# Batch in two halves, and a quarter of the steps with the batch on the partitions

**Trace summary.** The page is one execution under the profiler, slowest core; times in us unless marked ns, Lnnn a source line. Parts: engine busy times, 40 slices in busy tenths (PEclk is TensorE's granted clock), DMA queues, the critical chain, the costliest instruction groups (busy, mean ns, idle before and its releaser), DMA issues.

```text
span 249.4 us, 3164 instructions
## 1 busy us (share of the span) xinstructions
PE 236.1 (95%) x1224; PEld 84.9 (34%) x1224; DVE 168.3 (68%) x172; ACT 17.7 (7%) x28; POOL 108.8 (44%) x118
## 2 busy tenths in 40 slices
PE   6296899999999999999999999999999998999996
PEld 6031333333333333333333333333333323333441
DVE  0566437778777778878788787778788798860121
ACT  2001000000000000000001000000100200001212
POOL 5787777777777777777777710000000000000000
PEclk9679799999999999999999999999999999999999
DMA  3696311131413131413131402020208300000000
GB/s 76 147 258 177 140 26 28 26 109 30 110 26 113 26 110 29 110 26 110 29 111 27 109 14 84 3 84 7 80 0 303 121 0 0 1 3 0 0 0 0
DMA packets 8766, 16.56 MB, mean 66 GB/s; under 512 B 2881, under 2 KB 3521, under 8 KB 8752
## 3 DMA queue, kind: packets, MB, share of 16 engines
q1 hardware_dynamic: 5168, 12.69, 15.8%
q0 software_dynamic: 3584, 3.68, 8.6%
HBM read 16.36 MB, written 0.00 MB: 66 GB/s over the span
## 4 chain that ended last, share of the span: by engine, by line
PE 85%; DMA 8%; DVE 2%; issue 2%; SPq 2%; ACT 0%; DVEq 0%
PE ps L411 45%; PE ps L424 23%; DMA emb<-in_tbl 8%; PE ps L381 4%; PE ps L393 3%; PE ps L471 3%; PE ps L451 3%; PE ps L478 3%; DVE prod L333 1%; SPq L237 1%; PE ps L484 1%; PE ps L463 0%; DVE dense_w L357 0%; DVE dense_x L357 0%; SPq L233 0%
## 5 line engine op out<-in xcount | busy, mean ns | idle before, releaser
L333 DVE TENSOR_TENSOR prod<-ps,et 128x1024 f32<-128x1024 f32 x128 | 148.3, 1218 | 38.0 <-PE ps L411 37.8
L279 POOL DMA_INDIRECT emb<-in_tbl,ids_sb x112 | 108.1, 966 | 35.3 <-issue 33.8
L411 PE MATMUL ps<-et,kw 64*128 64x512 f32 x512 | 121.8, 607 | 0.4 <-DVE prod L333 0.4
L411 PEld LDWEIGHTS ps<-et,kw 64*128 64x128 f32 x512 | 45.2, 186 | 69.3 <-issue 69.3
L424 PE MATMUL ps<-prod,sel 128*32 128x512 f32 x512 | 61.6, 598 | 0.8 <-DVE prod L333 0.8
L381 PE MATMUL ps<-et,emb 125*64 125x512 f32 x68 | 21.6, 690 | 8.4 <-DMA emb<-in_tbl 8.4
L424 PEld LDWEIGHTS ps<-prod,sel 128*32 128x32 f32 x512 | 13.4, 109 | 44.2 <-issue 25.2
L343 DVE TENSOR_SCALAR et<-pij,row_of 125x512 f32<-125x512 int32 x34 | 14.8, 497 | 18.4 <-PE ps L381 11.2
L292 ACT ACTIVATE et<-ps 128x512 f32<-128x512 f32 x16 | 9.6, 598 | 155.0 <-PE ps L393 131.2
L381 PEld LDWEIGHTS ps<-et,emb 125*64 125x64 f32 x68 | 6.8, 160 | 21.2 <-DMA emb<-in_tbl 11.4
L393 PEld LDWEIGHTS ps<-ident,emb 128*128 128x128 f32 x56 | 5.9, 140 | 10.9 <-issue 9.4
(11 more groups left out here) (24 smaller groups left out, 19.1 us busy)
## 6 DMA issues: line engine op xcount, KB each, us to landing
kw<-in_k_chunks SPq DMA_DIRECT2D x16, 512.0 KB, 3.6
emb<-in_tbl,ids_sb POOLq DMA_INDIRECT x112, 2.4
w_sb<-in_w SPq DMA_DIRECT2D x2, 512.0 KB, 6.5
pij<-in_ids_t SPq DMA_DIRECT2D x2, 500.0 KB
emb<-in_tbl SPq DMA_DIRECT2D x3, 250.0 KB
w_sb<-in_w_t SPq DMA_DIRECT2D x1, 512.0 KB, 4.3
emb<-in_tbl SPq DMA_DIRECT2D x1, 312.5 KB
w1d_raw<-in_w_dense SPq DMA_DIRECT2D x1, 256.0 KB, 6.4
```

The source lines that it names most:

```text
L279: pool.indirect_dma_start(emb[:, bt, f * D:(f + 1) * D], None, tables[f], bass.IndirectOffsetOnAxis(ids_sb[:, f, bt:bt + 1].bitcast(U32), ...
L333: nc.vector.tensor_tensor(prod[:, k % PROD_SLOTS, :, :], t_banks(k), p_i, ALU.mult).then_inc(prod_ready, 1)
L411: last = nc.tensor.matmul(t_banks(k)[:, jj, :], kw[own, c, at * P:(at + 1) * P], et[own, places[jj], :], start=True, stop=True)
```

**Starting point.**

| | before |
|---|---|
| device time, median of 3 | 250.61 us (250.52 to 251.17) |
| the profiled execution's device time | 251.21 us |
| its span | 249.4 us |
| TensorE busy | 236.1 us (95%) |
| DVE busy | 168.3 us (68%) |
| POOL busy | 108.8 us (44%) |
| ScalarE busy | 17.7 us (7%) |
| one-hot lookup matmuls (L381) | 21.6 us busy |
| contractions (L411) | 121.8 us busy, 512 instructions |
| pair sums (L424) | 61.6 us busy, 512 instructions |
| products (L333) | 148.3 us busy, 128 instructions |

**Reference program.**

```python
rows, cols = np.triu_indices(32, k=1)
p = feat_emb[:, rows, :]
q = feat_emb[:, cols, :]
pij = jnp.einsum('bpe,dpe,bpd->bp', p, kernel, q)
z = pij @ W.T + b
h = jnp.concatenate([z, dense_ctx], axis=1)
h = jnp.maximum(h @ W_top1 + b_top1, 0.0)
h = jnp.maximum(h @ W_top2 + b_top2, 0.0)
y = h @ W_top3
```

**Patch.** The batch is worked off in two halves of 256 samples, each with all its gathers, steps and linear layers; half 0's linear layers stand between steps of half 1 and take slots of the same ring. The one-hot lookups are gone: all 16 couples are gathered, 4 gathers a couple and half. A step of kind "pair", "singles" or "diags" does two joins at 256 columns each, which makes four contractions instead of two, and the product still has 1,024 elements a partition. A step of kind "rows" (16 of the 64 steps of a half) takes 128 samples as the stationary side and the matrices as the moving one, 512 columns for four joins and one field; DVE multiplies with the untransposed `emb` and then reduces each 64 values along the row, in place of the selector matmuls. These row sums are transposed once in each half. The diff, cut to its core:

```diff
@@ -23,71 +27,116 @@
 DENSE = 16
 H1 = 512
 H2 = 256
...
+ROW_BLOCKS = ((6, 0), (8, 0), (9, 1), (11, 0), (12, 0), (13, 1), (14, 2), (15, 0))
+ROW_SLOTS = 2
...
+def half_steps():
+    steps, at = [], 0
+    for a in range(QUADS):
+        for n in range(4 * a, 4 * a + 4):
+            for b in range(a):
+                if (n, b) in ROW_BLOCKS:
+                    steps += [("rows", n, 4 * b, at, bt) for bt in range(HBT)]
+                else:
+                    steps += [("pair", n, 4 * b + 2 * part, at + 2 * part, 0) for part in range(2)]
+                at += 4
+            if n % 4 >= 2:
+                steps.append(("pair", n, 4 * a, at, 0))
+                at += 2
+        steps += [("singles", 4 * a + 3, 4 * a, at, 0), ("diags", 4 * a + 3, 4 * a, at + 2, 0)]
+        at += 4
+    return steps
...
+SUMMED = [i for i, s in enumerate(STEPS) if s[0] != "rows"]
+BY_ROWS = [i for i, s in enumerate(STEPS) if s[0] == "rows"]
...
+    first = {}
+    for i, (kind, n, m, at, bt) in enumerate(STEPS):
+        for c in ((n,) if kind in ("pair", "rows") and n >= 4 else range(n + 1)):
+            first.setdefault(c, i)
+    plan = []
+    after = {}
+    def due(step, *item):
+        after.setdefault(step, []).append(item)
+    for h in range(HALVES):
+        base = h * N_STEPS
+        for b in range(SUMS):
+            end = base + SUMMED[SUM_STEPS * (b + 1) - 1]
+            if h < HALVES - 1 or b < SUMS - 1:
+                due(end + SUM_LAG, "sums", h, b)
+        due(min(base + BY_ROWS[-1] + 3, HALVES * N_STEPS - 1), "rows_out", h)
+        if h < HALVES - 1:
+            end = base + N_STEPS - 1 + SUM_LAG
+            due(end + 1, "z_early", h)
+            due(end + 1, "z_late", h)
+            due(end + 3, "h1", h, 0)
+            due(end + 4, "h1", h, 1)
+            due(end + 6, "h2", h)
+            due(end + 8, "y", h)
+    for h in range(HALVES):
+        for i in range(N_STEPS):
+            plan += [("couple", h, c) for c in range(COUPLES) if max(first[c] - (1 if c < 8 else 2), 0) == i]
+            plan.append(("step", h, i))
+            plan += after.get(h * N_STEPS + i, [])
+    last = HALVES - 1
+    plan += [("z_early", last), ("sums", last, SUMS - 1), ("z_late", last), ("h1", last, 0), ("h1", last, 1),
+             ("h2", last), ("y", last)]
+    return plan
+PLAN = make_plan()
+SLOT_USES = [item for item in PLAN if item[0] in ("step", "z_early", "h1", "h2", "y")]
+TP_USES = [item for item in PLAN if item[0] in ("couple", "rows_out")]
...
+def groups_of(step):
+    kind, n, m, at, bt = step
+    if kind == "pair":
+        return [(m, n), (m + 1, n)]
+    if kind == "rows":
+        return [(m + x, n) for x in range(4)]
+    return [(m, m + 1), (m + 2, m + 3)]
...
+        def banks(*use):
+            s = SLOT_USES.index(use) % T_SLOTS
             return ps[:, 2 * s:2 * s + 2, :]
...
+            for h in range(HALVES):
+                for c in range(COUPLES):
+                    for bt in range(h * HBT, (h + 1) * HBT):
+                        for f in (2 * c, 2 * c + 1):
+                            pool.indirect_dma_start(
+                                emb[:, bt, f * D:(f + 1) * D], None, tables[f],
+                                bass.IndirectOffsetOnAxis(ids_sb[:, f, bt:bt + 1].bitcast(U32), 0),
+                            ).then_inc(gathered[h][c], 16)
...
+            def multiply(h, i):
+                kind, n, m, at, bt = STEPS[i]
+                s = h * N_STEPS + i
+                t = banks("step", h, i)
+                dve.wait_ge(t_ready, s + 1)
+                if kind == "rows":
+                    r = h * len(BY_ROWS) + BY_ROWS.index(i)
+                    if r >= ROW_SLOTS:
+                        dve.wait_ge(rows_reduced, r - ROW_SLOTS + 1)
+                    e = emb[:, h * HBT + bt, 2 * m * D:2 * (m + 4) * D].unsqueeze(1).broadcast_to([P, 2, 8 * D])
+                    nc.vector.tensor_tensor(row_prod[:, r % ROW_SLOTS, :, :], t, e, ALU.mult).then_inc(prod_ready, 1)
+                    return
+                a = h * len(SUMMED) + SUMMED.index(i)
+                if a >= PROD_SLOTS:
+                    dve.wait_ge(pairs_summed, (a - PROD_SLOTS) // SUM_STEPS + 1)
+                if kind == "diags":
+                    e = et[:, m:m + 4, cols(h)].rearrange("p (g j) b -> p j g b", j=2)
+                else:
+                    pick = slice(m, m + 2) if kind == "pair" else slice(m, m + 3, 2)
+                    e = et[:, pick, cols(h)].unsqueeze(1).broadcast_to([P, 2, 2, HB])
+                nc.vector.tensor_tensor(prod[:, a % PROD_SLOTS, :, :].rearrange("p j (g b) -> p j g b", b=HB),
+                                        t.rearrange("p j (g b) -> p j g b", b=HB), e, ALU.mult).then_inc(prod_ready, 1)
+            def reduce_rows(h, i):
+                s = h * N_STEPS + i
+                r = h * len(BY_ROWS) + BY_ROWS.index(i)
+                beta, bt = divmod(BY_ROWS.index(i), HBT)
+                dve.wait_ge(prod_ready, s + 1)
+                nc.vector.tensor_reduce(row_sums[:, h * HBT + bt, 16 * beta:16 * (beta + 1)],
+                                        row_prod[:, r % ROW_SLOTS, :, :].rearrange("p j (x d) -> p (j x) d", d=D),
+                                        AXES.X, ALU.add).then_inc(rows_reduced, 1)
             nc.vector.memset(sel[:, :], 0.0).then_inc(sel_ready, 1)
...
+            before = None
+            for item in PLAN:
+                kind, h = item[:2]
+                if kind == "step":
+                    i = item[2]
+                    multiply(h, i)
+                    if before is not None:
+                        reduce_rows(*before)
...
+            def wait_slot(*use):
+                u = SLOT_USES.index(use)
+                if u < T_SLOTS:
+                    return
+                before = SLOT_USES[u - T_SLOTS]
+                if before[0] == "step":
+                    pe.wait_ge(prod_ready, before[1] * N_STEPS + before[2] + 1)
+                elif before[0] == "y":
+                    pe.wait_ge(y_ready, before[1] + 1)
+                else:
+                    ready = {"z_early": z_ready, "h1": h1_ready, "h2": h2_ready}[before[0]][before[1]]
+                    if before[0] == "h1":
+                        ready = ready[2 * before[2]:2 * before[2] + 2]
+                    for taken in ready:
+                        pe.wait_ge(taken, 1)
...
+            def transpose_couple(h, c):
+                u = TP_USES.index(("couple", h, c))
+                pe.wait_ge(gathered[h][c], 16 * 2 * HBT)
+                if u:
+                    pe.wait_ge(tp_taken, u)
+                for b in range(HBT):
+                    last = nc.tensor.transpose(ps[:, TP, b * P:(b + 1) * P],
+                                               emb[:, h * HBT + b, 2 * c * D:2 * (c + 1) * D], ident[:, :])
                 last.then_inc(transposed, 1)
-            def contract(k):
-                kind, m, n = STEPS[k]
-                if kind == "group":
-                    c, at = divmod(GROUP_STEP.index(k), CHUNK_GROUPS)
-                    places = (n, n)
+            def transpose_rows(h):
+                u = TP_USES.index(("rows_out", h))
+                pe.wait_ge(rows_reduced, (h + 1) * len(BY_ROWS))
+                pe.wait_ge(tp_taken, u)
+                for b in range(HBT):
+                    last = nc.tensor.transpose(ps[:, TP, b * P:(b + 1) * P], row_sums[:, h * HBT + b, :], ident[:, :])
+                last.then_inc(transposed, 1)
+            def contract(h, i):
+                step = STEPS[i]
+                kind, n, m, at, bt = step
+                groups = groups_of(step)
+                for c in range(at // 8, (at + len(groups) - 1) // 8 + 1):
+                    pe.wait_ge(chunk_loaded[c], 16)
+                pe.wait_ge(tp_taken, TP_USES.index(("couple", h, n)) + 1)
...
+                    for x, (m, n) in enumerate(groups):
+                        for jj in range(2):
+                            own = slice(jj * D, (jj + 1) * D)
+                            right = (m, n)[jj] if kind == "diags" else n
+                            last = nc.tensor.matmul(t[:, jj, x * HB:(x + 1) * HB],
+                                                    kw[own, (at + x) * P:(at + x + 1) * P],
+                                                    et[own, right, cols(h)], start=True, stop=True)
                 last.then_inc(t_ready, 1)
...
+            def sum_pairs(h, b):
+                done = SUM_STEPS * b
+                pe.wait_ge(prod_ready, h * N_STEPS + SUMMED[done + SUM_STEPS - 1] + 1)
+                f, within = divmod(done, FILL_STEPS)
+                fill_steps = min(FILL_STEPS, len(SUMMED) - f * FILL_STEPS)
+                if within == 0 and (h or f):
+                    pe.wait_ge(pij_ready, fill_taken(h, f - 1) if f else fill_taken(h - 1, FILLS - 1))
                 for x in range(2 * SUM_STEPS):
...
+                    a = h * len(SUMMED) + done + x // 2
```

(270 more changed lines are left out.)

244 lines of the change are left out of this document (50 added, 194 removed).

**Outcome.** New time over old: 1.079, so slower.

The kernel after takes 270.84 us (median, 269.16 to 272.51) against 250.89 us before in the same comparison: 1.079 times the time, 95% interval 1.075 to 1.084. The profiled execution after has a span of 269.0 us, against 249.4 us.

The account below looks back on a forecast made before the run. DVE was to set the loop's pace at 1.5 us a step: half 0 to about 122 us, half 1's 96 us and half 0's MLP less slack to 226, tail about 16: 242 us, 232 to 252 in 8 of 10.

Parts of the forecast that it names:

- Row steps move the pace from TensorE to DVE: In the loop, one row step in four costs DVE 1.43 us a step on average, TensorE 1.29, so DVE sets the pace.
- The loop then gains nothing by itself, at 1.5 us a step: In the loop, three PSUM slots can't fully even out row steps of 2.3 us of DVE each; 1.5 us a step taken.
- Step 11 of half 0 starts when couple 7 lands, near 42 us: In half 0, couple 7 is the 32nd gather, landed near 42 us; 53 steps follow it, to about 122 us.
- Half 0's linear layers find slack in half 1: 8 of 13 us exposed: In half 1's loop, half 0's MLP, some 13 us of TensorE, finds about 5 us of slack: to 226 us.
- Half 1's first 11 steps go at the loop's pace: In half 1, the gathers are in by then, so all 64 steps take 1.5 us each, 96 us.
- The tail falls from 28.1 to 16 us: At the end, the tail of 28.1 us for 512 columns halves in matmuls but not in fixed waits: about 16.
- Slower only if matmuls of 256 columns don't hide their weight loads: In the contractions, unhidden loads might add 0.2 us to each of 96 steps, giving about 260 us; slower had chance 0.10.

**Why the prediction was wrong.**

The forecast was faster, 242 us; the kernel became slower, 270.84 us. The main cause is the 32 row reductions on DVE. With them left out the changed kernel takes 243.6 us, with them 270.8. They cost 27.2 us, and the pair sums that they replace are worth far less: with the row steps undone and the two halves kept the kernel takes 251.5 us, the time of before within 1 us. So, undone in this order, from before to after: the halves, with the dropped one-hot lookups, +1 us, row steps without their reductions -7.9 us, reductions +27.2 us. The kernel without reductions ran once; the runs of the kernel after lie within 1.7 us of their median.

Point by point:

- *Row steps move the pace from TensorE to DVE.* Right, and so was the price: 1.1 us a reduction was estimated, 1.13 us from one start to the next was measured (189.06 to 190.18, 191.31 to 192.44), 1.21 us each by itself. DVE's work came to 1.44 us a step (76.5 us in 53 steps), for an estimate of 1.43. The Trainium skill (VectorE: DVE Perf Modes, The perf-mode tier table) says that `tensor_reduce` only exists in the slowest mode. The trace agrees: it takes 1.21 us for 1,024 float32 elements a partition, as long as the float32 product (1.22).
- *The loop then gains nothing by itself, at 1.5 us a step.* This is the step that failed. The loop did not stand still, it lost; the forecast's own 1.5 us a step against 1.4 before was a loss already, and too small: the 53 steps from a half's step 11 on took 1.61 and 1.55 us each. They took 85.5 and 82.3 us in the two halves; with the row steps undone, 77.9 and 77.5 us; without their reductions, 71.7 us in half 1. The mean of DVE was right, but only 0.07 us a step was added to it for DVE's waits. In fact a row step keeps DVE for 2.3 us while TensorE, three slots ahead at most, stands; and behind pair sums DVE still waits 0.8 to 2.8 us for TensorE. In half 1 these waits came to 5.8 us, 0.11 a step. In half 0 they came to 6.8 us, and DVE spent another 2.1 us on preparing the dense inputs. That three slots are too few to even this out is read from the timeline; no run varied their number.
- *Step 11 of half 0 starts when couple 7 lands, near 42 us.* Its product started at 49.1 us. Gathers go out every 1.25 us from 3.0 us on, so the 32nd, the last of couple 7, was issued at 41.8 us; half of all gathers took 2.4 us or more from there to landing, an estimate of about 44 for this one. TensorE was then at pair sums and took the couple up at 45.2, and the reductions of the first row block held DVE until 49.1 (start, us, engine, operation):

```profile
41.80 0.94 POOL L320 DMA_INDIRECT emb<-in_tbl,ids_sb  x1 [0.30 <-issue]
43.38 1.92 PE L511 MATMUL ps<-prod,sel 128*32 128x512 f32 x16
45.24 0.44 PE L463 MATMUL ps<-ident,emb 128*128 128x128 f32 x2
```

  With the row steps undone it was 47.8, so about 1.2 of the 7 us are the reductions'. The rest is the gathers' landing and the work queued on TensorE and DVE around it. The slow clock before 40 us (pair sums of 3.61 us for 1.92) may have added to that work; no run shows by how much.
- *Half 0's linear layers find slack in half 1: 8 of 13 us exposed.* Left out, they give back 14.8 us, 13.1 of them in the stretch where they stand. They stand behind steps 2 to 9 of half 1, whose first row block is steps 8 and 9; TensorE was short there and stayed busy without a gap for 35.3 us while DVE worked 15.5. The 5 us of slack had not been tied to the place where the layers stand. Moved behind later row steps they cost only 5.2 us less: the idle time there comes in pieces of 1 us, the layers in pieces of up to 4.6 us.
- *Half 1's first 11 steps go at the loop's pace.* The forecast took 1.5 us for every one of its 64 steps, 16.5 us for these. Without the layers they took 22.2 us. TensorE enters half 1 with no step ahead: DVE's last product of half 0 ended at 134.60 us, and the first contraction of half 1 started at 134.74. It also started at the 1.2 GHz level, and its 16 matmuls took 3.62 us for 2.00.
- *The tail falls from 28.1 to 16 us.* Nearly right: 16.8 us from the last product's end, 18.3 from the last contraction's. But the 10 us won there are less than the 13 to 15 us that the same layers cost in the loop. Half 0's head wins some 4 us more (19 products done at 60 us, 16 before, at 1.4 us each), and this about cancels out, as the 1 us measured for the halves says.
- *Slower only if matmuls of 256 columns don't hide their weight loads.* They do: 3.72 us for four steps against 3.70. The Trainium skill (TensorE: Matmul & The Clock Gate, The mechanism) has weight loads overlap matmuls in flight when they go to other rows of the array, and these alternate between two halves of 64 rows; the trace agrees. The kernel became slower by another way than the one named.

Where the 27 us between the forecast span of 242 and the measured 269.0 lie: head 7, half 0's 53 steps 5.5, half 1's layers 5, its first 11 steps 5.5, its other 53 steps 3, tail 1. No single term is as large as the 20 us by which the kernel became slower; the reductions enter most of them.

Not settled: the pair sums spared are 15.0 us of TensorE (63.5 us busy with all pair steps, 48.5 with a quarter of them row steps), but row steps without reductions gave back only 7.9 us. TensorE's busy time fell by the same 7.9 us (224.5 to 216.5), because the contractions rose by 6.2 us (124.9 to 99.7 and 31.4) and the first linear layer, which has the row sums as one more chunk, by 1.7. The row steps' own contractions cost as much as a pair step's, 0.98 us a step; the 96 pair steps left went up to 1.04. Why they did wasn't tested: shorter runs of matmuls between other work are a guess. Nor was it tested what the halves and the dropped one-hot lookups are worth each.

**What to carry to other kernels.**

Work taken off the bounding engine is worth no more than the second engine's slack, and here that was 0.3 us a step (1.46 us of TensorE against 1.16 of DVE) with 1.13 us put on each step that changed: compare the two engines in that step, not over the mean of all steps, when only a few buffers lie between them. Work meant to hide under another stage has to be checked against the engine that is short at that very place, and it hides only in pieces as small as the gaps. A second half of the work starts with its own empty pipeline: price its first steps apart. Price each part of a double change against the kernel with the other part alone: the two halves of the batch were neutral, and a forecast gain at head and tail had covered the loop's loss.

**What the runs showed of the hardware.**

A float32 reduction along the row cost DVE as much per input element as a product that reads PSUM, although it writes 16 elements instead of 1,024. Halving the columns of the contractions cost nothing in a run of four steps (3.72 us, 3.70 before), but a single step by itself took 1.14 us, against 0.93 in the run. While TensorE waited 4.0 to 4.3 us for each of the first gathers, the granted clock fell to the 1.2 GHz level, and the first pair sums after it took 3.61 us instead of 1.92. It also fell later, in the middle of the kernel: from 130 to 140 us it was 0.83 on average, where TensorE had waited three times 0.56 us between transposes, and 16 contractions took 3.62 us instead of 2.00. Two stretches in the columns of the table by stretches (the clock is the third number from the end), and the sums and contractions in the timeline:

```profile
10.00:20.00 10.00, 1.65 (x6) 0.58 (x4) 0.00 (x0) 0.77 (x2) 7.56 (x9) 0.50 0.14 26
130.00:140.00 10.00, 8.30 (x54) 4.75 (x52) 6.96 (x7) 1.53 (x4) 7.56 (x9) 0.83 0.13 25
```

```profile
35.63 3.61 PE L511 MATMUL ps<-prod,sel 128*32 128x512 f32 x16
...
134.74 3.62 PE L495 MATMUL ps<-et,kw 64*128 64x256 f32 x16
```
